# A gated two-layer transformer block with 34 experts on 8 cores: wider transfer rows, first keys without a split, a tiled first attention, middle results in PSUM, and a new order on every engine

## The chip, the cores and the metric

One Trainium2 chip, all 8 cores in one launch. Each core computes 4 of the 32 batch rows and needs nothing from the others. The metric is device time in microseconds of the slowest core, smaller is better. The profile is one execution on the slowest core, core 1.

## The reference, cut to what matters

`x` and `ctx` have shape (32, 128, 256), all fp32. Four steps follow each other, each on the layer-normed result of the one before and added to `x` under a tanh gate:

```python
x = x + tanh(g_xattn[0]) * attention0(ln(x), ctx, ctx)   # 8 heads of 32, keys and values are ctx itself
x = x + tanh(g_ffn[0])   * ffn0(ln(x))                   # relu(s*W1+b1)*W2 over 16 hidden, 64 channels
x = x + tanh(g_xattn[1]) * attention1(ln(x), ctx)        # 16 heads of 64, with q, k, v and out weights
x = x + tanh(g_ffn[1])   * moe(ln(x))                    # 32 experts, 8 per token, plus 2 shared ones
# moe: sc = sigmoid(h @ gate_w.T) + gate_bias; the best 4 of 8 groups by their two largest sc;
#      the 8 largest of those; weights = sigmoid / their sum * 2.5
#      sum over experts of (silu(h @ w_gate.T) * (h @ w_up.T) * weight) @ w_down.T, then the shared ones
```

## The kernel before

Five engines run lists of instructions written out by hand; they meet only at semaphores. Each engine takes its list strictly in order, so an instruction that waits holds all behind it. A core has four batches `b` of 128 tokens (two pairs `p`), and everything stays on the chip from the first load to the store.

Large products are made in `three_passes` (lines 60 to 64): each operand is split into a high part, rounded by ScalarE (`*_high`), and a low part, which GpSimd or VectorE subtracts (`*_low`); TensorE then multiplies high by high, high by low and low by high. TensorE has 8 PSUM banks of 128x512.

- **Loads** (SyncE): `x` in two pieces, `pack_a` (identity, head rows, gates), `ctxT` and `ctx` per pair in rows of 1 to 2 KB, the four attention weights (1 MB each, through two raw buffers), `pack_b`, then one 384 KB transfer per expert through three.
- **First attention** (`Attention0`): for each batch and each half `kk` of the features, keys masked for four heads (`mask_keys`, L463) are multiplied as 128x512 with the queries (L387); VectorE takes the maxima (L424), ScalarE the exponentials, TensorE transposes the probabilities (L402), VectorE and ScalarE copy them, and `values` (L412) multiplies with the probabilities as weights and 32 moving columns. `output` (L437) and `residual` (L455) end the batch on VectorE.
- **Between them** TensorE fills its time with units of `Projections` (`fill`): K, V of pair 0, K, V of pair 1, in 12 matmuls of 256 or 6 of 512 columns each; X (a transposition of normed rows) and Q follow once the dense layer is done.
- **Dense layer** (`ReluFfn`): for each pair 8 steps; ScalarE makes a hidden piece into SBUF (L567), VectorE adds it into a sum (`second_sums`, L578, L581). `last_product` (L550) needs all 8.
- **Second attention** (`Attention1`): 8 steps `u`: scores (L638, 64-row tiles), maxima (L689, one per bank), exponentials, normalising (L699), transposition (L646), values (L665, 64-column tiles), a three-pass output product, a residual (L717).
- **Router**: norm, transposition (L775), logits (L784), sigmoid on VectorE (L808, L810), then some 30 small VectorE instructions (`Routing`, L856 to L937), which work in SBUF and are spread over the first three experts.
- **Experts** (`Experts`): for each of 2 shared and 32 routed ones `gate_and_up` (12 matmuls of 512 columns), silu, product, split, `down` (12 of 256) and, for each of 4 batches, one VectorE add from the bank (`add`, L1042). The gate product of expert e+2 stands ahead of `down` of e. `store` writes the four batches from SyncE.

## Time and profile before

| | us |
|---|---|
| two runs | 276.65 and 295.77, median 286.21 |
| the profiled execution | 275.83 |
| its span on core 1, first to last instruction | 274.0 |
| spans of the 8 cores | 271.3 to 274.0 |
| busy on core 1: TensorE matmul | 248.3 (91%) |
| VectorE, ScalarE, GpSimd | 196.4, 147.3, 121.9 |
| chain that ended last: TensorE, VectorE, ScalarE | 68%, 18%, 5% |

The time of the profiled execution is 1.83 us longer than its span. Busy shares say little about a stage: TensorE is full from 140 to 268 us and has its idle time before and after that. A matmul's row in the timeline is longer than the distance to the next one, since matmuls overlap; in the chain of waits the rows hold only the part that counts.

### The profile page before, as it was taken

How to read it: one execution, taken by the hardware profiler on the slowest of the kernel's cores; microseconds unless marked ns; L12 is line 12 of the kernel's file. 1: busy time of each engine (PE TensorE's matmuls, PEld its weight loads, DVE VectorE, ACT ScalarE, POOL GpSimd, SP SyncE). 2: the span in 40 equal slices, each digit the busy share in tenths (PEclk: the TensorE clock that was granted, in tenths of full speed). 3: DMA queues.
4: the chain of work that ended last, by engine and by line, in shares of the span. 5: the costliest groups of instructions: out<-in, count | busy, mean ns of one | idle time of the engine just before them, and what ended most of it. 6: DMA issues, size and time to landing. Idle time of an engine off the chain costs nothing.

```text
span 274.0 us, 4757 instructions; the slowest of 8 cores (271.3 to 274.0 us)
## 1 busy us (share of the span) xinstructions
PE 248.3 (91%) x1672; PEld 214.5 (78%) x1672; DVE 196.4 (72%) x399; ACT 147.3 (54%) x388; POOL 121.9 (44%) x114
## 2 busy tenths in 40 slices
PE   0789998798798998996999999999999999999994
PEld 0358988678697887895778888888888888888893
DVE  2367568878468989946998666676686676776766
ACT  2789866174379888654145553453543544534420
POOL 2579993515300013529157964535435435345200
PEclk9999999999799999999999999999999999999999
DMA  6954400000040001103202442332332432321002
GB/s 151 300 186 157 152 4 2 0 0 0 2 173 2 2 0 57 48 16 89 83 0 66 131 148 67 110 109 67 113 91 85 115 78 97 115 65 52 0 0 77
DMA packets 7734, 20.64 MB, mean 75 GB/s; under 512 B 800, under 2 KB 2464, under 8 KB 7200
## 3 DMA queue, kind: packets, MB, share of 16 engines
q1 hardware_dynamic: 7712, 20.36, 24.0%
q8 instruction: 13, 0.21, 0.3%
q14 instruction: 9, 0.07, 0.1%
HBM read 19.83 MB, written 0.52 MB: 74 GB/s over the span
## 4 chain that ended last, share of the span: by engine, by line
PE 68%; DVE 18%; ACT 5%; issue 4%; DMA 2%; POOL 1%; DVEq 1%; SPq 0%; ACTq 0%
PE bank L62 19%; PE bank L63 18%; PE bank L64 18%; DVE a_update L581 3%; PE bank L387 3%; DVE probs L699 3%; DVE x_normed L172 2%; ACT probs L729 2%; DMA ctxT<-in_ctxT 2%; PE bank L638 2%; PE bank L646 2%; PE bank L402 1%; PE bank L412 1%; DVE x_resident L1042 1%; DVE a_oT_low L710 1%
## 5 line engine op out<-in xcount | busy, mean ns | idle before, releaser
L1008 POOL TENSOR_TENSOR w_low<-w_raw,w_high 128x768 fp32r<-128x768 f32 x34 | 63.1, 1858 | 53.6 <-ACT w_high L988 53.6
L1002 ACT ACTIVATE gu_high<-gu 128x512 fp32r<-128x512 f32 x34 | 21.5, 632 | 74.8 <-PE bank L64 62.1
L1042 DVE SCALAR_TENSOR_TENSOR x_resident<-bank,combine,x_resident 128x256 f32<-128x256 f32 x136 | 56.3, 477 | 0.0
L62 PE MATMUL bank<-hT_high,w_high 128*128 128x512 f32 (+1 forms) x144 | 55.4, 385 | 0.2 <-issue 0.2
L63 PE MATMUL bank<-hT_high,w_low 128*128 128x512 f32 (+1 forms) x144 | 54.9, 381 | 0.0
L64 PE MATMUL bank<-hT_low,w_high 128*128 128x512 f32 (+1 forms) x144 | 54.5, 379 | 0.0
L1018 DVE TENSOR_TENSOR gu<-silu,bank 128x512 f32<-128x512 f32 x34 | 23.4, 688 | 36.7 <-ACT silu L995 34.9
L62 PE MATMUL bank<-w_high,gu_high 128*128 128x256 f32 x136 | 38.5, 283 | 1.0 <-POOL gu_low L1027 0.7
L64 PE MATMUL bank<-w_low,gu_high 128*128 128x256 f32 x136 | 38.2, 281 | 0.0
L63 PE MATMUL bank<-w_high,gu_low 128*128 128x256 f32 x136 | 38.2, 281 | 0.0
L64 PEld LDWEIGHTS bank<-hT_low,w_high 128*128 128x128 f32 x144 | 27.0, 188 | 5.5
L62 PEld LDWEIGHTS bank<-hT_high,w_high 128*128 128x128 f32 x144 | 27.0, 188 | 5.2 <-DVE gu L1018 0.7
L63 PEld LDWEIGHTS bank<-hT_high,w_low 128*128 128x128 f32 x144 | 27.1, 188 | 3.9
L988 ACT ACTIVATE w_high<-w_raw 128x768 fp32r<-128x768 f32 x34 | 28.2, 836 | 0.0
L62 PEld LDWEIGHTS bank<-w_high,gu_high 128*128 128x128 f32 x136 | 25.5, 188 | 3.3 <-POOL gu_low L1027 1.6
L63 PEld LDWEIGHTS bank<-w_high,gu_low 128*128 128x128 f32 x136 | 25.5, 188 | 1.2
L64 PEld LDWEIGHTS bank<-w_low,gu_high 128*128 128x128 f32 x136 | 26.0, 191 | 0.0
L216 POOL TENSOR_TENSOR attn_w_low<-attn_w_raw,attn_w_high 128x512 fp32r<-128x512 f32 x16 | 20.6, 1305 | 10.5 <-ACT attn_w_high L211 10.3
L729 ACT ACTIVATE probs<-bank,a_minus_max 128x128 f32<-128x128 f32 x64 | 22.7, 406 | 2.0 <-DVE a_minus_max L689 2.0
L163 POOL TENSOR_TENSOR n_veps<-n_mv,eps 128x1 f32<-128x1 f32 x12 | 2.8, 236 | 45.1 <-DVE n_mv L154 45.0
L995 ACT ACTIVATE silu<-bank 128x512 f32<-128x512 f32 x34 | 20.2, 595 | 1.4 <-PE bank L64 1.4
L1027 DVE TENSOR_TENSOR gu_low<-gu,gu_high 128x512 fp32r<-128x512 f32 x26 | 17.7, 681 | 0.0
(148 smaller groups left out, 507.5 us busy)
## 6 DMA issues: line engine op xcount, KB each, us to landing
w_raw<-in_experts SPq DMA_DIRECT2D x34, 384.0 KB, 3.1
attn_w_raw<-in_attn_w SPq DMA_DIRECT2D x4, 1024.0 KB, 8.1
constants_b<-in_pack_b SPq DMA_DIRECT2D x1, 607.0 KB, 11.8
x_resident<-in_x SPq DMA_DIRECT2D x2, 256.0 KB, 3.7
ctxT<-in_ctxT SPq DMA_DIRECT2D x2, 256.0 KB, 6.1
ctx<-in_ctx SPq DMA_DIRECT2D x2, 256.0 KB, 7.1
out_x<-x_resident SPq DMA_DIRECT2D x4, 128.0 KB, 1.9
constants_a<-in_pack_a SPq DMA_DIRECT2D x1, 68.5 KB, 2.9
```

The costliest lines, as they stand in the source:

```text
L62: pe.matmul(out, ah, bh, start=first, stop=False)
L63: pe.matmul(out, al, bh, start=False, stop=False)
L64: return pe.matmul(out, ah, bl, start=False, stop=last)
L216: pool.tensor_tensor(self.l[c][:, at], self.raw[:, c % 2, at], self.h[c][:, at].bitcast(F32), ALU.subtract)\
L729: ins = act.activation(self.pr[:, par, hh, :], self.k.bank[2 * par + e][:, m * P:m * P + P], ACT.Exp, bias=self.nmax[:, par, m, e:e + 1], ...
L988: act.activation(self.wh[:, r, :], self.raw[:, e % RAW, :], ACT.Copy).then_inc(self.high_done, 1)
L995: act.activation(self.silu[:, e % 2], self.BG[e % 2][:], ACT.Silu).then_inc(s["silu_done"], 1)
L1002: act.activation(self.gh[:, e % 2], self.gu[:, e % 2], ACT.Copy).then_inc(s["hi_done"], 1)
L1008: pool.tensor_tensor(self.wl[:, r, :], self.raw[:, e % RAW, :], self.wh[:, r, :].bitcast(F32), ALU.subtract)\
L1018: dve.tensor_tensor(self.gu[:, e % 2], self.silu[:, e % 2], self.BU[e % 2][:], ALU.mult)\
L1027: eng.tensor_tensor(self.gl[:, e % 2], self.gu[:, e % 2], self.gh[:, e % 2].bitcast(F32), ALU.subtract)\
L1042: dve.scalar_tensor_tensor(xb, self.BY[e % 2][b // 2][:, b % 2 * D:b % 2 * D + D], self.router.comb[:, b, e:e + 1], xb, ALU.mult, ALU.add)\
```

## The change

- **Transfers.** `x`, `ctxT` and `pack_a` of a pair arrive in one transfer (`block0` with 1,160 and `block1` with 1,024 floats per partition), `ctx` in one; keys and values weights come in four halves, value half first, and are laid out by quarters.
- **First keys.** The K units of pair 0 multiply the raw fp32 weights and `ctxT` directly, 16 matmuls instead of 48 in place of three passes, and wait for no split.
- **First attention.** Scores use two 64-row tiles of 256 columns, into two pairs of banks (three single banks before); masks are made for two heads instead of four; the values product has `ctx` as 32-column weights and 128 moving columns, and its result is copied by ScalarE and transposed back (`copy_output`, `turned_back`, new). Its update stays in PSUM.
- **Dense layer.** Hidden pieces go to two PSUM banks instead of eight SBUF pieces; ScalarE waits for the sum two steps back.
- **Second attention.** One reduction over two banks for the maxima.
- **Routing** works with one operand in PSUM throughout, fewer instructions for the group scores.
- **Experts.** The two shared experts are accumulated into one pair of banks, and added once (4 adds fewer). `down` of expert 2 waits for the routing to be done. The last expert is split in halves, two adds of the one before it go over ScalarE and GpSimd, and stores go out on two queues.
- **Order.** All five lists are written out anew.

```diff
-            sp.dma_start(self.xs[:, pair, :], a["x"][pair].rearrange("b p d -> p b d")).then_inc(self.x_loaded[p], 16)
...
+        sp.dma_start(self.blocks[p][:], self.a[f"block{p}"][0]).then_inc(self.block_loaded[p], 16)
...
+        if kind == "K" and p == 0:
+            pe.wait_ge(k.block_loaded[0], 16)
+            pe.wait_ge(w.half_loaded[w.KEY][n // 2], 16)
...
+                    ins = pe.matmul(bank[:, j * 2 * P:(j + 1) * 2 * P], raw[:, kk, j * P:j * P + P],
+                                    k.ctxT(0)[:, kk].rearrange("p b t -> p (b t)"), start=kk == 0, stop=kk == K2 - 1)
...
-        pe.matmul(self.S[n % 3][:], self.qT[:, b, kk, :], self.keys[:, b, kk].rearrange("p j t -> p (j t)"),
-                  start=True, stop=True).then_inc(s["s_ready"], 1)
+        for g in range(2):
+            r = slice(g * 2 * DH0, (g + 1) * 2 * DH0)
+            ins = pe.matmul(self.S[n % 2][:, g * BANK:g * BANK + 2 * P], self.qT[r, b, kk, :],
+                            self.keys[r, b, kk].rearrange("p j t -> p (j t)"), start=True, stop=True)
...
-            pe.wait_ge(s["ov_copied"], b)
+            pe.wait_ge(s["added"], b)
...
-            ins = pe.matmul(self.BO[:, at], self.pT[:, b % 2, h, :], k.cv[:, b, at], start=True, stop=True)
+            ins = pe.matmul(self.BO[j * DH0:(j + 1) * DH0, kk * P:kk * P + P], k.cv[:, b, h * DH0:(h + 1) * DH0],
+                            self.pT[:, b % 2, h, :], start=True, stop=True)
+    def turned_back(self, pe, b):
+        pe.wait_ge(s["ot_copied"], b + 1)
+        for kk in range(K2):
+            ins = pe.transpose(self.BW[:, kk * P:kk * P + P], self.oT[:, kk, :], self.k.ca("ident"))
...
-        self.h = [proj.qT[:, 0], k.pr[:].rearrange("p i h t -> p (i h t)").rearrange("p (j t) -> p j t", t=2 * P)]
+        self.h = [k.bank[i][:, 0:2 * P] for i in range(2)]
...
+        if j >= 2:
+            act.wait_ge(s["g_step"][p], j - 1)
...
-        self.sc, self.comb = sb("scores", [P, NB, E]), sb("combine", [P, NB, NE])
+        self.sc, self.comb = self.k.bank[6][:, 0:NB * E].rearrange("p (b e) -> p b e", b=NB), sb("combine", [P, NB, NE])
...
+        if e == 2:
+            pe.wait_ge(self.routing.routed, 1)
...
+                               e >= 2 or (e == 0 and b % 2 == 0), e >= 2 or (e == 1 and b % 2 == 1))
```

TensorE's list at the start, before; `bank` is PSUM, `qT` holds the masked keys here, `ctxT` and `attn_w` are the context and the attention weights:

```order
L377 MATMUL bank<-constants_a,x_normed 128x128 x4
L387 MATMUL bank<-qT,a_qT 128x512
L377 MATMUL bank<-constants_a,x_normed 128x128 x2
L387 MATMUL bank<-qT,a_qT 128x512 x2
L377 MATMUL bank<-constants_a,x_normed 128x128 x2
L387 MATMUL bank<-qT,a_qT 128x512
L402 MATMUL bank<-constants_a,probs 128x128 x8
L387 MATMUL bank<-qT,a_qT 128x512
L412 MATMUL bank<-ctx,probsT 128x32 x8
```

and of the change (L310 is the first keys, L471 the new transposition back):

```order
L420 MATMUL banks<-block,x_normed 128x128 x2
L437 MATMUL banks<-qT,a_qT 128x256 x2
L310 MATMUL banks<-block,attn_w_raw 128x256 x4
L437 MATMUL banks<-qT,a_qT 128x256 x2
L420 MATMUL banks<-block,x_normed 128x128 x4
L310 MATMUL banks<-block,attn_w_raw 128x256 x4
L453 MATMUL banks<-block,probs 128x128 x8
L437 MATMUL banks<-qT,a_qT 128x256 x4
L463 MATMUL banks<-probsT,ctx 32x128 x8
L310 MATMUL banks<-block,attn_w_raw 128x256 x4
L471 MATMUL banks<-block,a_oT 128x128 x2
```

The first keys, which stood behind the scores of the third batch, now stand between the scores of the first.

VectorE's list in the dense layer's first pair, before (`a_update` holds the sums there, L321 copies a projection, L424 is the last but one maximum of the first attention):

```order
L578 TENSOR_SCALAR a_update<-qT,constants_b 128x256
L321 COPY v<-bank 128x512
L581 SCALAR_TENSOR_TENSOR a_update<-qT,constants_b,a_update 128x256 x3
L424 TENSOR_REDUCE a_minus_max<-bank 128x4
L437 SCALAR_TENSOR_TENSOR a_update<-bank,gates_tanh,a_inverse_sum 128x256
L455 TENSOR_TENSOR x_resident<-x_resident,a_update 128x256
L581 SCALAR_TENSOR_TENSOR a_update<-qT,constants_b,a_update 128x256
L321 COPY v<-bank 128x512
L448 COPY probsT<-bank 128x512
```

and of the change (`f_g` holds the sums):

```order
L505 SCALAR_TENSOR_TENSOR banks<-banks,gates_tanh,a_inverse_sum 128x256
L523 TENSOR_TENSOR block<-banks,block 128x256
L649 TENSOR_SCALAR f_g<-banks,constants_b 128x256
L652 SCALAR_TENSOR_TENSOR f_g<-banks,constants_b,f_g 128x256
L164 BN_STATS n_stats<-block 128x6
L166 BN_AGGR n_mv<-n_stats 128x2
L652 SCALAR_TENSOR_TENSOR f_g<-banks,constants_b,f_g 128x256
L516 COPY probsT<-banks 128x512
L652 SCALAR_TENSOR_TENSOR f_g<-banks,constants_b,f_g 128x256
L358 COPY v<-banks 128x512
```

All maxima of the first attention now stand ahead of the first sum, and each sum has its hidden piece in PSUM.

TensorE's list at the router (`w_high` is an expert's weight, `hT` the normed input), before:

```order
L64 MATMUL bank<-attn_w_low,a_oT_high 128x256
L784 MATMUL bank<-constants_b,hT 128x32 x4
L62 MATMUL bank<-hT_high,w_high 128x256
...
L64 MATMUL bank<-hT_low,w_high 128x256
L775 MATMUL bank<-constants_a,x_normed 128x128 x2
L784 MATMUL bank<-constants_b,hT 128x32 x4
L62 MATMUL bank<-hT_high,w_high 128x256
```

and of the change:

```order
L67 MATMUL banks<-hT_low,w_high 128x256
L857 MATMUL banks<-block,x_normed 128x128 x2
L866 MATMUL banks<-constants_b,hT 128x32 x6
L857 MATMUL banks<-block,x_normed 128x128 x2
L65 MATMUL banks<-hT_high,w_high 128x256
...
L67 MATMUL banks<-hT_low,w_high 128x256
L866 MATMUL banks<-constants_b,hT 128x32 x2
```

The third batch's transposition now also stands behind the last output product, and twelve expert matmuls stand between the fourth's transposition and its logits.

## Rows read from the trace of the kernel before

**Rows 1.** Windows of core 1: length, busy PE, PEld, DVE, ACT, POOL, clock, DMA.

```profile
0.00:22.00 22.00, 12.16 (x48) 7.03 (x49) 10.46 (x25) 13.98 (x49) 12.15 (x22) 1.00 0.66 198
22.00:72.00 50.00, 43.97 (x295) 38.78 (x294) 36.74 (x71) 29.90 (x79) 31.17 (x40) 1.00 0.12 43
72.00:122.00 50.00, 47.30 (x486) 42.34 (x485) 39.80 (x64) 37.89 (x158) 8.09 (x11) 0.97 0.13 41
122.00:140.00 18.00, 14.92 (x94) 12.29 (x94) 14.56 (x41) 6.73 (x12) 9.22 (x8) 1.00 0.23 66
140.00:268.00 128.00, 128.00 (x744) 112.50 (x742) 91.25 (x192) 58.76 (x92) 61.22 (x35) 1.00 0.27 81
268.00:274.00 6.00, 1.94 (x15) 1.54 (x13) 3.58 (x9) 0.00 (x0) 0.00 (x0) 0.91 0.26 87
```

**Rows 2.** Timeline of the start: start, length, engine, line, operation, count, idle before.

```profile
3.94 0.43 DVE L152 BATCH_NORM_STATS2 n_stats<-x_resident 128x6 f32<-128x256 f32 x1 [3.94 <-DMA x_resident<-in_x]
7.80 3.30 ACT L463 ACTIVATE qT<-ctxT,constants_a 128x256 f32<-128x256 f32 x8 [3.48 <-DMA ctxT<-in_ctxT]
...
9.56 2.07 PE L387 MATMUL bank<-qT,a_qT 128*128 128x512 f32 x2 [1.36 <-ACT qT L463]
```

**Rows 3.** The page's DMA issues: KB each, median us from issue to landing.

```profile
w_raw<-in_experts SPq DMA_DIRECT2D x34, 384.0 KB, 3.1
```

**Rows 4.** The chain of waits, TensorE pieces of both attentions: start, length, count.

```profile
17.34 0.86 PE bank L387 x2
18.20 1.87 PE bank L412 x16
...
22.33 0.44 PE bank L402 x4
...
91.61 1.09 PE bank L638 x16
...
95.74 1.02 PE bank L665 x16
```

**Rows 5.** Timeline of TensorE, four waits ahead of 72 us and the first key product.

```profile
22.52 0.37 PE L62 MATMUL bank<-ctxT_high,attn_w_high 128*128 128x256 f32 x1
...
42.37 0.63 PE L402 MATMUL bank<-constants_a,probs 128*128 128x128 f32 x4 [1.06 <-DVE a_update L437]
...
50.42 1.13 PE L550 MATMUL bank<-constants_b,a_update 128*128 128x256 f32 x4 [0.98 <-DVE a_update L581]
...
65.61 1.13 PE L550 MATMUL bank<-constants_b,a_update 128*128 128x256 f32 x4 [0.85 <-DVE a_update L581]
...
71.60 1.09 PE L275 MATMUL bank<-constants_a,x_normed 128*128 128x128 f32 x4 [1.99 <-DVE x_normed L172]
```

**Rows 6.** Timeline of VectorE, sums of the dense layer and the last norm.

```profile
48.86 1.51 DVE L581 SCALAR_TENSOR_TENSOR a_update<-qT,constants_b,a_update 128x256 f32<-128x256 f32 x1
...
61.49 4.07 DVE L581 SCALAR_TENSOR_TENSOR a_update<-probs,constants_b,a_update 128x256 f32<-128x256 f32 x5
...
124.38 1.88 DVE L172 TENSOR_SCALAR x_normed<-x_resident,n_mv,n_rstd 128x256 f32<-128x256 f32 x1 [0.93 <-POOL n_rstd L166]
```

**Rows 7.** The page's costliest groups: busy us, mean ns, idle before.

```profile
L1042 DVE SCALAR_TENSOR_TENSOR x_resident<-bank,combine,x_resident 128x256 f32<-128x256 f32 x136 | 56.3, 477 | 0.0
```

**Rows 8.** Window of core 1 behind the wait at 71.60; the clock is third from the end.

```profile
72.00:74.00 2.00, 2.00 (x16) 1.67 (x16) 0.00 (x0) 1.19 (x3) 0.00 (x0) 0.50 0.03 8
```

**Rows 9.** Timeline of TensorE and VectorE at the router.

```profile
126.32 0.44 PE L775 MATMUL bank<-constants_a,x_normed 128*128 128x128 f32 x2 [1.80 <-DVE x_normed L172]
...
128.49 1.50 DVE L808 TENSOR_SCALAR scores<-scores 128x128 f32<-128x128 f32 x1 [0.28 <-ACT scores L800]
...
139.69 0.38 PE L62 MATMUL bank<-w_high,gu_high 128*128 128x256 f32 x1 [0.37 <-POOL gu_low L1027]
```

**Rows 10.** Timeline of the end: the last adds and the stores.

```profile
268.36 3.22 DVE L1042 SCALAR_TENSOR_TENSOR x_resident<-bank,combine,x_resident 128x256 f32<-128x256 f32 x8
...
270.43 1.81 SPq L978 DMA_DIRECT2D out_x<-x_resident  x4
```

More of the change, by code:

```diff
@@ L8 @@
+import math
 from contextlib import ExitStack
@@ L1050, in gate_and_up @@
         pe.wait_ge(self.low_done, e + 1)
-        if e == 0:
-            pe.wait_ge(self.router.sem["lo_done"], end)
+        if e < 2:
+            for b in range(first, end):
+                pe.wait_ge(self.router.lo_done[b], 1)
             pe.wait_ge(self.a1.sem["exp_done"], 2 * self.a1.STEPS)
@@ L1316, in _ @@
-            router.shared_weights(dve)
-            a1.residual(dve, NB - 1)
-            dve.wait_ge(a1.sem["added"], NB)
-            norm3.moments(dve, NB - 1)
-            norm3.apply(dve, NB - 1)
-            router.low(dve, NB - 1)
-            router.sigmoid(dve)
-            routing.steps[0](dve)
-            for e in range(NE):
+            a1.copy_probs0(dve, 0)
+            a1.normalised(dve, 1)
+            a1.maxima(dve, 3)
+            proj.copy(dve, False, 25)
+            a1.copy_probs0(dve, 1)
```

1033 lines of the change are left out of this document (632 added, 401 removed).

## The prediction

> **What bounds the kernel now.** I read the windows first. TensorE is busy for all of the 128 us from 140 to 268 at a granted clock of 1.00, that is 2.4 GHz [rows 1]; this stage is the 34 experts, and the change takes no matmul column from it. What can be won is TensorE's idle time elsewhere: 22 - 12.16 = 9.8 us up to 22, 50 - 43.97 = 6.0 up to 72, 2.7 up to 122, 3.1 up to 140 and 6 - 1.94 = 4.1 at the end [rows 1], together 25.7. Then the timeline, for what each wait hangs on. The reader is to see four kinds: transfers at the start (the first score is at 9.56, because masks wait for `ctxT` until 7.80 [rows 2]); VectorE's work for the first attention and the dense layer, which TensorE waits for at 42.37, 50.42, 65.61 and 71.60 [rows 5]; the norm and the sigmoid ahead of the router and the first experts [rows 9]; adds and stores at the end [rows 10].
>
> The sum is made against the profiled execution, 275.8 us. It agrees with the lower of the two runs shown (276.65); their median, 286.2, lies halfway to one of 295.8, and nothing in this profile accounts for that one.
>
> **The start.** The first block is 594 KB. An expert's 384 KB land in 3.1 us [rows 3]; `x`, issued at 0.72, is there at 3.94; and the 836 KB that had to be there for the masks took until 7.80 [rows 2], a pace at which 594 KB would land at 5.8. So it lands between 3.9 and 5.8, and I take 4.8. Statistics, inverse deviation, norm, two transpositions and a copy behind it are some 3.1 us (7.1 from 3.94 would hold too, but there VectorE waited for the second half of `x`), so the first score starts at 7.9, 1.7 us earlier.
>
> **TensorE's work up to the second attention.** First keys: 48 matmuls of 256 columns at about 0.117 us are 5.6 us; now 16 in fp32. One fp32 product of 512 columns takes 0.86 [rows 4], so one of 256 takes 0.43 and the 16 take 6.9: +1.3. Scores: 8 times 0.86 now. The nearest row for two 64-row tiles is L638, 1.09 for 8 products of 128 columns [rows 4]; the same 1,024 columns at the full-array rate are 1.72, so pairs overlap to 0.64. That makes 0.55 per score and -2.5 in all; bounds 0.43 and 0.86. Values: four times 1.87; the nearest row is L665 with 64-column tiles, 1.02 for 8 products of 128 columns [rows 4]. With 32-column tiles it may be 0.5; I take 1.0: -3.4. Transposing back is 8 times 0.11 (0.44 for four [rows 4]): +0.9. A first matmul behind a row of another kind starts some 0.1 us late (L62 at 22.52 has a row of 0.37 where its followers have 0.28 [rows 5]), and there are about 22 such borders more: I take +1.0, bounds 0 and 2.2. Sum -2.7, between -7.5 and +0.5.
>
> The Trainium skill, TensorEngine Tiling (Array Packing), section Key Properties, says that changing the tiling mode drains TensorE, and its Gotcha 2 that column tiles exclude fast weight loads; both speak against this part of the change. If each of the 22 borders cost a drain of 0.4 us, the sum above would be 8 us worse. The trace does not show it: the pieces of L638 and L665 in the chain [rows 4] hold whatever a border costs, and both are shorter than at the full-array pace.
>
> TensorE was busy for 12.2 + 44.0 = 56.1 us up to 72 [rows 1]. With -2.7 that is 53.4; begun at 7 without any wait, it would be done at 60.4. So 11.6 us is the most that this part can give.
>
> **What VectorE allows.** The first keys now fill TensorE's waits between the first scores, instead of starting at 22.52 [rows 5]. That alone moves no chain. The chain is: 8 exponentials (ScalarE, 1.4 us each, with splits between them), then the dense layer, on VectorE. I followed the four lists by hand with the durations of before: all exponentials done at 32, first sum at 36.4, about where it was, since the new copy and transposition back (0.4 + 0.2 + hops of 0.1 per batch) and the two instead of three score buffers use up the earlier start. Behind it VectorE has 16 sums. They cost up to 1.51 with both inputs in SBUF, and 0.81 in the stretch at 61.49 [rows 6]; the expert add of the same shape with one input in a bank costs 0.477 over 136 instances, while GpSimd is at work beside it [rows 7]. So 16 at 0.55 with the hop: 8.8 us. With 8 copies at 0.6, 6 statistics at 0.6, 6 norms at 0.35, 6 residual steps at 0.45 and one split, that is 22.7 us; two waits for GpSimd's inverse deviation and two for the last product add 3.7. 36.4 + 26.4 = 62.8 for the normed rows of the second pair, which TensorE waited for until 71.60 [rows 5]. Gain 8.8. The wait there also halved the clock: 0.50 from 72 to 74 [rows 8], 1.2 GHz, and 16 score products took 3.1 us instead of 2.2. With a shorter wait half of that 0.9 goes: 0.4. **Together -9.2.** Least: nothing (below). Most: -11.6 and -0.9.
>
> ScalarE's wait for the sum two steps back costs nothing as long as it is ahead (0.56 per piece against 0.55 per sum); if not, the splits of the query weights behind it are late next, with some 8 us to spare. GpSimd's and SyncE's queues: query weights are split by about 46 and needed at 54.
>
> **Second attention.** TensorE is idle for 2.7 of 50 us [rows 1]. One maximum of 1,024 elements instead of two of 512 spares VectorE at most 0.1 per step, hidden. I take -0.8 from the order, bounds -2.5 and +2.
>
> **Router and routing.** Before, TensorE waited 1.80 for the last norm, which took 1.88 behind GpSimd's weight splits [rows 6, 9], and about 0.9 more around the logits. Now twelve expert matmuls (1.4), a transposition and logits (1.1) stand behind the last output product while residual, statistics, inverse deviation and norm (2.9) run: a wait of 0.8 is left. The sigmoid's first step, 1.50 [rows 9], becomes some 0.3 from PSUM, so the two waits of 0.5 ahead of `down` 0 and 1 (the second is at 139.69 [rows 9]) vanish. Sum -2.9, bounds -4 and 0. `down` of expert 2 now waits for the routing. From the first product on VectorE needs 12.7 us for routing, three products, and one add, TensorE has 14 us queued ahead: no wait, with 1.3 us to spare.
>
> **Experts and end.** 128 us stay. At the end 8 adds take 3.22 [rows 10]; now 7 follow the low part, half of the last `down` starts 0.4 earlier, and two queues share the stores, four of which now take 1.81 to issue [rows 10]. -0.9, bounds -2 and 0.
>
> **Sum:** -9.2 - 0.8 - 2.9 - 0.9 = -13.8; 275.8 - 13.8 = **262.0 us**. 2% of the time of before is 5.5 us, about what a measurement of this kernel can tell from no change.
>
> **Rivals.**
> - *TensorE becomes the bound everywhere:* every wait ahead of 140 goes. -11.6 - 0.9 - 2.5 - 3.6 - 1.5 = -20, **256**. For it: 25.7 us of idle time. Against it: VectorE's chain above is 2 us longer than TensorE's work.
> - *The first attention passes its gain on only in part:* the four batches pass one after another, since `transposed_probs` now waits for `added`, and first keys make the next score late. Then the first sum is 4 us later and the end at **266 to 270**.
> - *No gain ahead of 72:* VectorE, ScalarE and GpSimd hold each other. GpSimd's list has inverse deviations of the first attention between the key splits, and TensorE's fillers (K and V of the second pair) need those. A late residual then stops the fillers too. The first term is 0: **271.2**, no change.
> - *Slower:* the denser TensorE does not keep its clock. Place: all from about 60 us on. Price: the two runs of before lie 19.1 us apart; if that were a lower clock over the 128 us of the experts, it is 15%, and over the 200 us from 60 to the end 30 us: **292**. It decides from 20 us lost on, that is when the lower clock holds for over 130 us. Against it: 1.00 in every window from 74 on, with TensorE full for 128 us [rows 1].
>
> The Trainium skill, TensorE: Matmul & The Clock Gate, section Seeing it yourself, has the rule behind this last one: with three cores of a die in dense matmuls the clock goes to 13/16. By that figure the experts' 128 us would be 30 us longer (an estimate from the page); the profiled execution does not show it.
>
> **Chances.** The forecast, 257.5 to 266.5: 0.58. All waits gone, 254 to 257.5: 0.11. Part of it, 266.5 to 270.3: 0.16. No gain ahead of 72, 270.3 to 281.3: 0.10. Slower: 0.05. So faster by over 2% has 0.85, within 2% 0.10, slower 0.05. The range 255.5 to 270 leaves out some 0.2: it reaches from the first rival to the second.
>
> **What would show it.** First score near 8 us, first-key rows between scores, L437 near 0.55 and L463 near 1.0 for 16; sums L652 at 0.48, never above 0.6; the second `last_product` near 57 and the normed rows of the second pair near 63; clock 1.00 there; `down` of expert 2 without a wait; TensorE full from about 126 on. Wrong it would be if the first sum starts after 40, if L437 or L463 do not overlap, or if the experts' stage is longer than 128 us.

## The result, and the profile after

The changed kernel takes **262.47 us** (median of nine runs, 261.42 to 263.13); the kernel before takes 276.3 beside it, and the ratio is 0.949 (95% interval 0.947 to 0.951). Some executions of any of these kernels run slower, with one die at a lower granted clock than the other, and whole times are compared without them. The forecast was 262.0. The total agrees, but it is made up of other parts than forecast: less was won ahead of the second attention, and more in it and behind it.

The profiled execution took 262.67 us, its span on core 7 is 260.4. The page of the changed kernel, busy time and the chain that ended last:

```profile
PE 241.3 (93%) x1680; PEld 208.9 (80%) x1680; DVE 181.3 (70%) x384; ACT 147.4 (57%) x389; POOL 122.2 (47%) x114
...
PE 84%; DVE 6%; POOL 2%; DMA 2%; issue 2%; ACT 1%; DVEq 1%; POOLq 0%
```

TensorE's share of the chain went from 68% to 84%, VectorE's from 18% to 6%. The windows, cut at the same places of the work as in [rows 1] (length, busy PE, PEld, DVE, ACT, POOL, clock, DMA):

```profile
0.00:22.00 22.00, 12.33 (x69) 8.27 (x70) 10.61 (x24) 12.43 (x38) 10.89 (x21) 1.00 0.64 198
22.00:68.00 46.00, 41.51 (x282) 33.69 (x281) 31.75 (x72) 31.10 (x88) 28.85 (x38) 0.96 0.13 47
68.00:113.00 45.00, 43.88 (x471) 39.56 (x470) 36.65 (x55) 38.67 (x158) 12.05 (x12) 1.00 0.18 54
113.00:128.00 15.00, 15.00 (x107) 13.93 (x106) 10.83 (x40) 6.63 (x12) 8.19 (x8) 1.00 0.17 51
128.00:256.00 128.00, 127.51 (x751) 112.56 (x750) 89.75 (x191) 58.54 (x94) 61.13 (x36) 1.00 0.27 81
256.00:260.40 4.40, 1.06 (x10) 0.86 (x8) 1.74 (x5) 0.00 (x0) 1.04 (x2) 1.00 0.36 119
```

The experts still take 128 us. From 113 to 128 TensorE has no idle time on this core, where [rows 1] had 3.1 us between 122 and 140. The timeline of the places that answer to [rows 2], [rows 5] and [rows 9] (start, length, engine, line, operation, idle before):

```profile
6.80 0.43 DVE L164 BATCH_NORM_STATS2 n_stats<-block 128x6 f32<-128x256 f32 x1 [6.80 <-DMA block<-in_block]
...
10.33 1.23 PE L437 MATMUL banks<-qT,a_qT 64*128 64x256 f32 x4 [0.61 <-DVE a_qT L478]
...
46.78 1.02 PE L617 MATMUL banks<-constants_b,f_g 128*128 128x256 f32 x4
...
53.83 0.63 PE L300 MATMUL banks<-block,x_normed 128*128 128x128 f32 x4 [1.65 <-DVE x_normed L184]
...
115.65 0.41 DVE L184 TENSOR_SCALAR x_normed<-block,n_mv,n_rstd 128x256 f32<-128x256 f32 x1 [0.93 <-POOL n_rstd L178]
...
118.74 0.30 DVE L891 TENSOR_SCALAR banks<-banks 128x128 f32<-128x128 f32 x1 [0.96 <-ACT banks L883]
```

The core shown has its first score later than before (10.33 against 9.56). It is one of the late ones: cores differ by over 2 us there. So the comparisons below go by the median over the eight cores of a profiled execution, at six marks read from each core's timeline of TensorE ("X1" is the transposition of the second pair's normed rows ahead of the second attention, at 71.60 in [rows 5]):

| us | first score | last product, pair 0 | X1 | last output product | `down` 0 | `down` 1 |
|---|---|---|---|---|---|---|
| before | 9.6 | 50.6 | 71.5 | 121.4 | 134.7 | 139.2 |
| changed | 9.1 | 45.8 | 66.0 | 111.2 | 122.4 | 126.6 |
| changed, measured again | 9.3 | 45.8 | 65.8 | 111.0 | 122.2 | 126.3 |
| block alone (e1) | 10.0 | 46.3 | 67.4 | 112.6 | 123.6 | 127.8 |
| norm alone (e2) | 9.2 | 45.9 | 63.5 | 108.7 | 119.6 | 123.8 |
| scores untiled (e3) | 9.0 | 47.0 | 68.0 | 113.2 | 124.3 | 128.5 |
| values untiled (e4) | 9.2 | 48.3 | 68.2 | 113.5 | 124.9 | 129.0 |
| pieces in SBUF (e5) | 9.3 | 46.2 | 67.8 | 113.0 | 124.2 | 128.4 |
| routing in SBUF (e6) | 9.0 | 45.1 | 66.1 | 111.3 | 122.3 | 128.6 |
| old order in the second attention (e7) | 9.1 | 45.8 | 66.2 | 115.2 | 130.7 | 134.8 |
| first keys split (e8) | 9.0 | 54.1 | 74.7 | 119.9 | 131.0 | 135.2 |
| norm alone and copy early (e9) | 9.1 | 45.4 | 64.0 | 109.2 | 120.1 | 124.3 |
| the same, blocks first (e10) | 9.0 | 45.5 | 64.1 | 109.3 | 120.5 | 124.6 |

Before, 1.4 us of expert products stood ahead of the last output product that now stand behind it. With these moved, the gain is 5.5 us up to X1, 3.3 in the second attention and 3.9 from there to `down` 1; from `down` 1 to the last product both kernels take 128.9, and the end is 0.5 shorter. Sum 13.2, and the whole times are 13.8 apart.

### The profile page after: what moved, and what is told of

It reads as the page before. It is cut to its first block, busy times and chain, and to the rows that moved or that the text cites. A ratio compares the mean times of both kernels' runs of the same rounds, so it can differ in the third digit from the quotient of the medians.

```text
span 260.4 us, 4792 instructions; the slowest of 8 cores (257.9 to 260.4 us)
## 1 busy us (share of the span) xinstructions
PE 241.3 (93%) x1680; PEld 208.9 (80%) x1680; DVE 181.3 (70%) x384; ACT 147.4 (57%) x389; POOL 122.2 (47%) x114
## 4 chain that ended last, share of the span: by engine, by line
PE 84%; DVE 6%; POOL 2%; DMA 2%; issue 2%; ACT 1%; DVEq 1%; POOLq 0%
PE banks L65 22%; PE banks L67 21%; PE banks L66 21%; PE banks L310 3%; PE banks L743 3%; PE banks L712 3%; PE banks L724 3%; DMA block<-in_block 2%; PE banks L437 2%; DVE x_normed L184 1%; POOL attn_w_low L239 1%; POOL n_rstd L178 1%; DVE block L1158 1%; PE banks L453 1%; PE banks L420 1%
## 5 line engine op out<-in xcount | busy, mean ns | idle before, releaser
L1158 DVE SCALAR_TENSOR_TENSOR block<-banks,combine,block 128x256 f32<-128x256 f32 x130 | 54.0, 477 | 1.6 <-PE banks L67 1.6
L67 PE MATMUL banks<-hT_low,w_high 128*128 128x512 f32 (+1 forms) x144 | 54.9, 381 | 0.0
L66 PE MATMUL banks<-hT_high,w_low 128*128 128x512 f32 (+1 forms) x144 | 54.7, 380 | 0.0
L65 PE MATMUL banks<-hT_high,w_high 128*128 128x512 f32 (+1 forms) x144 | 54.4, 378 | 0.0
L65 PE MATMUL banks<-w_high,gu_high 128*128 128x256 f32 x136 | 38.1, 280 | 0.5 <-DVE block L1158 0.5
L66 PE MATMUL banks<-w_high,gu_low 128*128 128x256 f32 x136 | 37.8, 278 | 0.0
L67 PE MATMUL banks<-w_low,gu_high 128*128 128x256 f32 x136 | 37.8, 278 | 0.0
L67 PEld LDWEIGHTS banks<-hT_low,w_high 128*128 128x128 f32 x144 | 27.1, 188 | 4.8
L66 PEld LDWEIGHTS banks<-hT_high,w_low 128*128 128x128 f32 x144 | 27.0, 188 | 4.3
L65 PEld LDWEIGHTS banks<-hT_high,w_high 128*128 128x128 f32 x144 | 27.0, 188 | 4.1
L239 POOL TENSOR_TENSOR attn_w_low<-attn_w_raw,attn_w_high 128x512 fp32r<-128x512 f32 x16 | 20.6, 1296 | 11.6 <-ACT attn_w_high L234 11.5
## 6 DMA issues: line engine op xcount, KB each, us to landing
attn_w_raw<-in_attn_kv SPq DMA_DIRECT2D x4, 512.0 KB, 11.6
```

The lines of the kernel that those rows point to most:

```text
L65: pe.matmul(out, ah, bh, start=first, stop=False)
L66: pe.matmul(out, al, bh, start=False, stop=False)
L67: return pe.matmul(out, ah, bl, start=False, stop=last)
L239: pool.tensor_tensor(self.l[c][:, at], self.raw[:, c % 2, at], self.h[c][:, at].bitcast(F32), ALU.subtract)\
L1158: dve.scalar_tensor_tensor(xb, self.outputs(e, b), self.router.comb[:, b, e:e + 1], xb, ALU.mult, ALU.add)\
```

## Experiments

The first four ran on a chip on which the kernel before takes 287.6 to 288.7 us (290.9 is the median with its slower executions), and the changed kernel was not run there. The granted clock of 2.4 GHz is not kept there while the experts run. The windows of e2:

```profile
68.00:113.00 45.00, 45.00 (x468) 40.96 (x467) 36.02 (x58) 36.84 (x154) 14.00 (x16) 1.00 0.17 54
...
128.00:150.00 22.00, 22.00 (x115) 19.64 (x114) 11.78 (x26) 9.65 (x16) 15.36 (x10) 0.81 0.25 75
150.00:240.00 90.00, 90.00 (x467) 79.56 (x467) 57.40 (x117) 39.05 (x60) 36.21 (x20) 0.86 0.29 88
```

From 68 to 113 us the clock is 1.00 here too, and no core falls to 0.81 before 123.7, so the marks can be set beside those of the other chips: the second attention takes 45.2 us in each of the four. Their whole times can be compared with each other only; what their expectations say of the whole against the changed kernel was not tested.

**The changed kernel again**, as the reference of its chip for e5, e7 and e8.

> The changed kernel once more, unaltered, so that the others have it beside them on the same chip. Ratio to the kernel before 0.945 to 0.955, as measured first; the normed rows of the second pair at a median of 66.0 us over the cores, the second attention 45.2 us long. If a run of the kernel before stands near 276 us it takes about 262.5; where the experts of both get a lower granted clock, as in the runs of the first four experiments (290.9 for the kernel before), near 276 to 278.

261.9 us, ratio 0.949 (0.943 to 0.955), and marks within 0.3 us of the first execution's: as expected.

**e1, is the first block late because of the transfers behind it?**

```diff
             k.load_block(sp, 0)
+            sp.wait_ge(k.block_loaded[0], 16)
             k.load_block(sp, 1)
```

> SyncE waits until the first block has landed before it issues any other transfer. Theory (the block is late because seven transfers issued right behind it share the 16 DMA engines with it): it lands near 5.0 us instead of 6.8, as its 580 KB would at the pace of an expert's 384 KB in 3.1 us, and the first score starts near 8.5 us instead of 10.33 on the core shown, under 8.3 on the others. The second block and the key weights come 3 to 4 us later, so the second pair's masks and the first keys are later by as much; the whole gains at most 1 us and may lose 1. Rival (the eight cores together, or a fixed latency, set the landing): the block lands at 6.3 or later, the first score moves by less than 0.5 us and the whole is 2 to 4 us slower.

The block landed between 4.25 and 5.21 us on all eight cores, against 4.62 to 6.84 in the changed kernel and up to 6.97 to 7.12 in e2, e3 and e4 on this same chip (mean 4.75 against 5.6 to 5.8). So the transfers behind it did delay it, by 1 us in the mean and by some 2 us on half of the cores. The first score was at 8.8 to 11.6, not 8.3. VectorE's list has the statistics of the third batch, which wait for the second block, ahead of the copy of the first queries, as core 3 shows:

```profile
5.21 0.43 DVE L164 BATCH_NORM_STATS2 n_stats<-block 128x6 f32<-128x256 f32 x1 [5.21 <-DMA block<-in_block]
...
9.97 0.43 DVE L164 BATCH_NORM_STATS2 n_stats<-block 128x6 f32<-128x256 f32 x1 [2.64 <-DMA block<-in_block]
...
10.57 0.39 DVE L478 COPY a_qT<-banks 128x256 f32<-128x256 f32 x1
```

X1 came 1.4 us later; 275.6 us. The theory held for the landing and missed what is queued behind the second block.

**e2, what the two norms beside GpSimd's splits cost.**

```diff
             norm2.inverse_deviation(pool, 0)
+            pool.wait_ge(norm2.xn_ready, 2)
             w.low(pool, 2, 3)
```

> GpSimd, once it has given the inverse deviations of the first pair ahead of the second attention, waits until VectorE has normed both batches before it goes on with the splits of the query weights. Theory (these two norms take 2.68 us instead of 0.75 because a split runs on GpSimd beside them, and TensorE's waits of 1.8 and 1.1 us and the lower granted clock from 56 to 59.5 follow from that): the norms take under 0.9 us, the transpositions start near 52.0 instead of 53.8, the low clock there goes, the normed rows of the second pair are there near 65.5 to 66.5 instead of 67.8, and the whole is 1.3 to 2.5 us faster. Rival (VectorE's sums and ScalarE's pieces bound this stretch anyway): the two norms are short, but the end moves by less than 0.5 us.

VectorE's timeline in the changed kernel and, below, in e2, with GpSimd's split beside it:

```profile
50.94 2.60 POOL L239 TENSOR_TENSOR attn_w_low<-attn_w_raw,attn_w_high 128x512 fp32r<-128x512 f32 x2
51.01 2.68 DVE L184 TENSOR_SCALAR x_normed<-block,n_mv,n_rstd 128x256 f32<-128x256 f32 x2 [0.55 <-POOL n_rstd L178]
```

```profile
50.57 0.73 DVE L184 TENSOR_SCALAR x_normed<-block,n_mv,n_rstd 128x256 f32<-128x256 f32 x2 [0.56 <-POOL n_rstd L178]
51.38 2.53 POOL L239 TENSOR_TENSOR attn_w_low<-attn_w_raw,attn_w_high 128x512 fp32r<-128x512 f32 x2 [0.85 <-DVE x_normed L184]
...
51.57 0.60 PE L300 MATMUL banks<-block,x_normed 128*128 128x128 f32 x4
```

Two norms of 0.37 us each had taken 2.68, because a split on GpSimd began 0.07 us ahead of them. The clock went with it. The window behind the wait in the changed kernel, first on core 7, most of it at the lower level of 1.2 GHz, then on core 1, which kept 2.4 GHz, and last in e2:

```profile
56.00:60.00 4.00, 4.00 (x13) 3.14 (x12) 2.74 (x5) 2.36 (x5) 2.10 (x3) 0.57 0.00 0
```

```profile
56.00:60.00 4.00, 4.00 (x24) 3.49 (x24) 2.87 (x6) 3.49 (x8) 1.69 (x2) 1.00 0.00 0
```

```profile
56.00:60.00 4.00, 4.00 (x33) 3.89 (x32) 2.63 (x6) 2.45 (x5) 2.92 (x4) 1.00 0.02 4
```

X1 is 2.5 us earlier, at 63.5, and 272.8 and 274.3 us are the shortest times of the four: confirmed at this mark, at the upper end. The eight cores tell the two effects apart. From the last product of pair 0 to X1 the six cores of the changed kernel that fell to 0.50 need 21.0 to 21.1 us, the two that did not (cores 1 and 4) 19.4 and 19.5, and all eight of e2 17.5 to 17.6. So the norms themselves are worth 1.9 us, and the clock that fell behind them 1.6 more on most cores.

**e3 and e4, the two tiled products.** e3 multiplies over all 128 rows, so that it leaves out the separation of two groups of heads and computes something else; e4 goes back to the untiled values product and leaves out `copy_output` and `turned_back`.

```diff
-            r = slice(g * 2 * DH0, (g + 1) * 2 * DH0)
+            r = slice(0, P)
```

```diff
-            kk, j = divmod(h, 4)
-            ins = pe.matmul(self.BO[j * DH0:(j + 1) * DH0, kk * P:kk * P + P], k.cv[:, b, h * DH0:(h + 1) * DH0],
-                            self.pT[:, b % 2, h, :], start=True, stop=True)
+            at = slice(h * DH0, h * DH0 + DH0)
+            ins = pe.matmul(self.BO[:, at], self.pT[:, b % 2, h, :], k.cv[:, b, at], start=True, stop=True)
```

> The two matmuls of each score of the first attention contract over all 128 rows instead of 64 rows each (the scores are then sums over two groups of heads, so the numbers are not the reference's). Theory (the two 64-row tiles overlap, which saves TensorE 0.3 us per score): a score takes 0.86 to 0.9 us instead of 0.55 to 0.6, eight of them 2.4 us more of TensorE's time, but of this only the first few lie on VectorE's and ScalarE's chain, so the first sum of the dense layer is 0.5 to 1.5 us later and the whole 0.5 to 1.5 us slower. Rival (tiling pays nothing): no change in the rows. Rival (each score's time counts in full): 2.5 us slower.

> The values product of the first attention is made as in the kernel before: eight products with 32 moving columns, the probabilities as the held operand, no copy of the result and no transposing back. Theory (the tiled form saves TensorE's time, 0.6 for 16 rows and 0.22 for turning back against 1.87 us, but its copy and its second product lengthen the chain of a batch by some 0.9 us): the two nearly cancel, the first sum moves by less than 1 us either way, and the whole stays within 1 us. Rival (the tiled form is what the gain ahead of the second attention comes from): 3 to 4 us slower.

TensorE's rows: first the changed kernel (two scores, then eight value products), then e3 (two scores), then e4 (eight value products):

```profile
20.05 1.13 PE L437 MATMUL banks<-qT,a_qT 64*128 64x256 f32 x8
21.11 0.65 PE L463 MATMUL banks<-probsT,ctx 128*32 128x128 f32 x16
```

```profile
20.52 1.89 PE L437 MATMUL banks<-qT,a_qT 128*128 128x256 f32 x8
```

```profile
22.17 1.97 PE L463 MATMUL banks<-ctx,probsT 128*128 128x32 f32 x16
```

Tiling saves 0.76 us per two scores and 1.3 per batch of values. The last product of pair 0, a mark ahead of which no core's clock fell, came 1.2 us later in e3, of 8 x 0.38 = 3.0 that TensorE needs more, and 2.5 later in e4, of 4 x 1.3 - 4 x 0.22 = 4.3. (At X1 it is 2.0 and 2.2, but that median also moves with the number of cores that fell to 0.50: six in the changed kernel, five in e3, three in e4.) The first sum is 1.3 later in e3, as expected, and 2.2 later in e4, where less than 1 was expected. So about half of TensorE's added time is passed on: its work counts ahead of X1, beside VectorE's chain.

**e5, the pieces in SBUF instead of PSUM.**

```diff
-        self.h = [k.bank[i][:, 0:2 * P] for i in range(2)]
...
+        self.h_all = sb("f0_h", [P, 2, 2 * P])
+        self.h = [self.h_all[:, i, :] for i in range(2)]
```

> The pieces that ScalarE hands to VectorE's 16 sums stand in two buffers of SBUF instead of in two banks of PSUM, in the same order and with the same two-deep exchange. Theory (a sum with both inputs in SBUF shares the way to SBUF with GpSimd and waits while GpSimd works; with one in a bank it never waits): sums 0.48 us where GpSimd is idle and up to 1.5 us beside its splits, 2 to 4 us more in all, the normed rows of the second pair 1 to 3 us later than in the changed kernel, the whole 1 to 3 us slower. Rival (the place of the input doesn't matter in this order): sums stay under 0.6 and the time within 0.5 us.

Measured 265.6 us, 3.7 more than the changed kernel on the same chip (261.9), X1 2.0 us later. A sum from a bank is 0.48 us in every row of the changed kernel; here (VectorE's timeline):

```profile
41.23 0.47 DVE L653 SCALAR_TENSOR_TENSOR f_g<-f_h,constants_b,f_g 128x256 f32<-128x256 f32 x1
42.22 1.79 DVE L653 SCALAR_TENSOR_TENSOR f_g<-f_h,constants_b,f_g 128x256 f32<-128x256 f32 x2
...
60.46 3.77 DVE L653 SCALAR_TENSOR_TENSOR f_g<-f_h,constants_b,f_g 128x256 f32<-128x256 f32 x5
```

The stretches of [rows 6] come back, and X1 is later by what was expected: confirmed there. The whole is not: 3.7 us is more than the 3 expected. Four cores of the profiled execution, the slowest one among them, have the slower pace of the experts that the last section describes, which takes them 1.5 us more; in the changed kernel on this chip two have it.

**e6, the routing in SBUF.** The sigmoid's values and seven small tiles are allocated in SBUF; same order.

```diff
-        self.sc, self.comb = self.k.bank[6][:, 0:NB * E].rearrange("p (b e) -> p b e", b=NB), sb("combine", [P, NB, NE])
+        self.sc, self.comb = sb("scores", [P, NB * E])[:].rearrange("p (b e) -> p b e", b=NB), sb("combine", [P, NB, NE])
...
-            t = k.bank[bank][:, at:at + math.prod(shape)]
+            t = sb(f"route{bank}_{at}", [P, math.prod(shape)])[:]
```

> The sigmoid's values and the small intermediate results of the routing stand in SBUF instead of in two PSUM banks; the order is unchanged. Theory (what the banks buy is that VectorE's small steps do not wait for GpSimd's splits of expert weights; before, one such step took 1.50 us instead of 0.3): one or two of the small steps, those beside a split on GpSimd, take 1 to 1.8 us, so that a gated product comes 1 to 2 us later and TensorE waits up to 1 us ahead of the first down products; the whole 0.3 to 1.5 us slower. Rival (the new order has put enough work of TensorE's in front): the steps are longer but nothing waits for them, no change within 0.5 us.

268.0 us, a ratio of 0.970 (0.967 to 0.972), some 5.8 more than 0.949 would give on that chip: more than either theory. From `down` 0 to `down` 1 it takes 6.3 us on every core instead of 4.2. The two comparisons of the routing, in the changed kernel and in e6:

```profile
122.50 0.42 DVE L979 TENSOR_TENSOR greater<-banks,group_score 128x256 f32<-128x256 f32 x1
122.84 0.42 DVE L980 TENSOR_TENSOR banks<-banks,group_score 128x256 f32<-128x256 f32 x1
```

```profile
122.81 1.44 DVE L979 TENSOR_TENSOR greater<-route,group_score 128x256 f32<-128x256 f32 x1
124.17 2.06 DVE L980 TENSOR_TENSOR route<-route,group_score 128x256 f32<-128x256 f32 x1
...
128.60 0.50 PE L65 MATMUL banks<-hT_high,w_high 128*128 128x512 f32 x1 [1.33 <-DVE gu L1127]
```

That is the stretched step of [rows 9] again (1.50). The rest of the loss, 3.5 us, is in the experts (132.3 us from `down` 1 to the last product instead of 128.7): see the last section. Routing in PSUM is therefore worth some 2.1 us by its steps; that the experts' pace changed with the addresses belongs to no theory here.

All of e2, e5 and e6 show one thing in this case's rows: a VectorE instruction that reads one input from PSUM keeps its time beside GpSimd, one with two inputs in SBUF (or an fp32 scalar operation from SBUF to SBUF, like the norm) may wait for it. The Trainium skill, SBUF — State Buffer, section Who interferes with whom, says the same, and that the one that starts first holds the shared ports for its whole instruction: the 0.07 us in e2 agree with that. The recorded starts do not settle it to the last hundredth: in the kernel before, a norm recorded 0.01 us ahead of its split was stretched as well (its rows stand in the next section).

**e7, the order of the second attention.** All four lists between X1 and the router's first split go back to the old order (some 200 lines; a cut from TensorE's part):

```diff
+            a1.transposed_probs(pe, 3)
             a1.scores(pe, 6)
-            a1.transposed_probs(pe, 4)
             a1.values(pe, 3)
             router.transposed(pe, 0)
+            a1.transposed_probs(pe, 4)
```

> The second attention in the order of the kernel before on all four engines, with everything else as changed (one maximum of 1,024 elements per step too). Theory A (the order gives most of the 4.5 us by which that stage became shorter, since the transposed probabilities no longer follow at once on the score products, and VectorE's normalisation has a product of TensorE's to hide under): from the normed rows to the last output product 48 to 49 us instead of 45.2, TensorE waits for VectorE's normalisation again, 3 to 4 us slower. Theory B (the granted clock of 0.50 at its start and the two normalisations that GpSimd's splits stretched made the kernel before slow, and both are gone with the shorter wait ahead of it): 45.5 to 46.5 us, under 1.5 us slower, unless the stretched normalisations of 2.8 us come back with the old places of the two splits (then 47).

273.6 us against 261.9. From X1 to the last output product 48.9 us instead of 45.2: theory A. These 3.7 us are all of the 3.3 that the stretch gained in like terms. The half clock of [rows 8] is not among them: only cores 1 and 2 fell to 0.50 there in the kernel before. The windows of that stretch, from X1 to the last output product, before on core 0 and on core 1 and in the changed kernel on core 7:

```profile
70.78:120.52 49.74, 46.32 (x485) 41.29 (x486) 39.82 (x64) 37.81 (x158) 8.04 (x11) 1.00 0.13 41
71.60:121.93 50.33, 47.63 (x485) 42.67 (x486) 39.80 (x64) 37.82 (x158) 8.02 (x11) 0.97 0.13 41
67.80:113.00 45.20, 44.08 (x471) 39.76 (x472) 36.65 (x55) 38.67 (x158) 12.05 (x12) 1.00 0.18 54
```

Six cores took 49.7 us at full clock and two 50.3, so the half clock cost 0.6 us where it came, and next to nothing in the median. In e7 TensorE waits for the normalisation again, one of them stretched by a split, and, behind the stage, for the last norm (VectorE, then TensorE, core 3):

```profile
99.46 2.84 DVE L780 TENSOR_TENSOR probs<-probs,a_inverse_sum 128x1024 f32<-128x1024 f32 x1
...
121.55 1.88 DVE L184 TENSOR_SCALAR x_normed<-block,n_mv,n_rstd 128x256 f32<-128x256 f32 x1 [2.77 <-POOL n_rstd L178]
```

```profile
102.35 1.09 PE L724 MATMUL banks<-block,probs 128*128 128x128 f32 x8 [0.75 <-DVE probs L780]
...
123.49 0.44 PE L857 MATMUL banks<-block,x_normed 128*128 128x128 f32 x2 [2.94 <-DVE x_normed L184]
```

From the last output product to `down` 0 another 4.3 us are lost (15.5 instead of 11.2), which I had not expected. The rows name two causes. One is GpSimd's list: it has the split of the router's input ahead of the last inverse deviation again, and the first expert split right behind it (core 3):

```profile
120.01 0.73 POOL L908 TENSOR_TENSOR hT_low<-hT,hT_high 128x256 fp32r<-128x256 f32 x1 [6.89 <-ACT hT L876]
...
121.48 3.65 POOL L1117 TENSOR_TENSOR w_low<-w_raw,w_high 128x768 fp32r<-128x768 f32 x2
```

So the norm waits 2.77 us for its inverse deviation and is then stretched to 1.88, and TensorE waits 2.94. The other is the clock behind that wait, which falls to 0.50 on all eight cores (core 3):

```profile
124.00:128.00 4.00, 4.00 (x23) 4.00 (x22) 1.11 (x3) 1.62 (x4) 1.13 (x1) 0.57 0.61 197
```

That is 1.7 us lost in this window. The places of GpSimd's splits belong to the order of this stage, and the router pays for them; a run with these places alone was not made. By the medians 8.5 of the 11.7 us are there at `down` 1. The rest is on the slowest cores: core 3 has the slower pace of the experts and ends 1.5 us later behind its last product, core 5 falls to 0.50 more often than the others.

**e8 and e11, the first keys.** e8 undoes the native product in the changed kernel, in its places, with the key weights loaded and split first; e11 makes it alone in the kernel before.

```diff
         if kind == "K" and p == 0:
-            pe.wait_ge(k.block_loaded[0], 16)
-            pe.wait_ge(w.half_loaded[w.KEY][n // 2], 16)
...
+            pe.wait_ge(w.low_done[w.KEY], n + 1)
+            pe.wait_ge(w.ctx_low_done, 1)
```

> The keys of the first pair are made in three passes from split weights again, in the places that the native product has in the order; the key weights are loaded and split ahead of the value weights for it. Theory (what the native product gives is not TensorE's time, of which it costs 1.3 us more, but that it needs no split, so that it can stand between the first scores): the first fill waits for two splits of context and weights on GpSimd, near 16 instead of 13.3 us, the following score and all behind it are 2 to 4 us later, and the whole 2 to 4 us slower. Rival (GpSimd's splits are quick enough, and TensorE gets 1.3 us back): no slower than the changed kernel.

> The kernel before with the first keys alone made by native fp32 products, in their old places in the order (the query weights' transfer waits for them). Theory (the native product pays only through the order that it allows): TensorE's work grows by 0.2 to 0.3 us per unit and 1.3 in all, the wait for the split at 22.5 us goes, but the scores and probabilities before it hold the fills there anyway: between 0.5 us faster and 1.5 us slower than the kernel before. Rival (the key split was what held the first attention up): 2 to 4 us faster by itself.

e8: 271.3 us, 9.4 more than the changed kernel, X1 8.9 later; a miss in size. TensorE waited 2.23 us for the first split at 14.62, as expected, and then 4.77 at 33.25 for the value weights, whose last split GpSimd now ends at 33.15:

```profile
14.62 0.58 PE L65 MATMUL banks<-ctxT_high,attn_w_high 128*128 128x256 f32 x1 [2.23 <-POOL attn_w_low L239]
...
33.25 0.76 PE L65 MATMUL banks<-attn_w_high,ctxT_high 128*128 128x512 f32 x1 [4.77 <-issue]
```

Behind this second wait all eight cores fall to 0.50, and four of them a second time ahead of X1. So part of the 9.4 us is the clock.

In e11 the product is the same as that of the change; `sp.wait_ge(self.projection_ready, 4)` is added ahead of the load of the query weights, which overwrites the raw keys. e11: 286.6 us, a ratio of 1.039 (1.035 to 1.043), outside both theories. The raw key weights must now stay until the last key unit, so the query weights are loaded at 33.03 instead of 20.38 (core 0), and ScalarE's list has their first split ahead of a copy that TensorE's next unit needs:

```profile
33.03 0.80 SPq L205 DMA_DIRECT2D attn_w_raw<-in_attn_w  x2
37.83 0.63 ACT L213 ACTIVATE attn_w_high<-attn_w_raw 128x512 fp32r<-128x512 f32 x1 [9.94 <-DMA attn_w_raw<-in_attn_w]
38.37 0.58 ACT L330 ACTIVATE kT<-bank 128x512 f32<-128x512 f32 x1
...
39.00 0.79 PE L62 MATMUL bank<-attn_w_high,ctxT_high 128*128 128x512 f32 x1 [6.06 <-ACT kT L330]
```

Around that wait the clock is at 0.50 for some 7 us or more on all eight cores. So e11 does not price the native product; it prices its insertion into an order not made for it. e8 has the same flaw. What the native product is worth by itself stays open; both runs show only that it cannot be taken out or put in without the order that goes with it.

**e9 and e10, a better kernel.** e9 is e2 with VectorE's copy of a value product put ahead of two sums; e10 also lets SyncE wait for the first block after it has issued both.

```diff
+            proj.copy(dve, False, 13)
             ffn.second_sums(dve, 1, 0)
             ffn.second_sums(dve, 1, 1)
-            proj.copy(dve, False, 13)
```

> The changed kernel with two edits: GpSimd waits for VectorE's norms of the first pair ahead of the second attention, as in the second experiment, and VectorE copies the value product behind them ahead of the first two sums of the second half of the dense layer instead of after them. Theory (TensorE is the bound from 52 us to the normed rows of the second pair once the norms are quick, so each of its waits there counts in full): the 2.5 us of the second experiment, and of the remaining wait of 1.05 us for that copy 0.4 to 0.9 us more: normed rows of the second pair at a median of 62.6 to 63.1 us, the whole 2.9 to 3.5 us faster than the changed kernel, near 259 us where that takes 262. Rival (the sums are the bound): the copy's edit gives nothing or costs 0.5 us, the whole gains 2.5 or less.

> The kernel of the run beside it with one more edit: SyncE issues both blocks, and the other transfers only when the first block has landed. Theory (on the four cores where the first block comes at 6.4 to 6.8 us instead of 4.7 the transfers queued by all cores slow it; with 1.1 MB a core outstanding instead of 3.9 it comes near 5.3 to 5.8 there): first score near 8.8 to 9.2 on those cores and 8.1 to 8.5 on the others, while the weights of keys and values come 3 us later, still ahead of their use or up to 1 us late: the slowest core 0 to 1 us faster. Rival (as in the first experiment, what is issued later arrives too late, here the first key weights): the first keys start 1 to 2 us later and the whole is 0.5 to 1.5 us slower.

In e10 the line `sp.wait_ge(k.block_loaded[0], 16)` stands behind the second block instead of ahead of it.

e9: 260.2 us (259.6 to 260.8), ratio 0.942 (0.939 to 0.944), against 0.949 (0.947 to 0.951) of the changed kernel: 2 us faster than it, and less than the 2.9 to 3.5 expected. From the last product of pair 0 to X1 it takes 18.6 us, e2 17.6: the copy's edit costs about 1 us there, so the rival held: the sums are the bound. e10: 261.8 us, 0.948 (0.945 to 0.951), 1.7 us slower than e9 on the same chip. Its theory missed; the size is near its rival's, but the first keys start at 11.0 to 14.1 us against 11.0 to 13.7 in e9 and not 1 to 2 us later, so what costs the 1.7 us stays open. The block landed at 4.5 to 4.7 us on four cores and still at 6.3 to 6.7 on the others: two blocks of 1.1 MB together are enough to delay the first. e2 alone was not timed on a chip that keeps its clock; by its marks it would be 0.5 to 1 us ahead of e9.

## Why the prediction was right in its total, and where it was wrong

That 262.0 stands beside 262.5 is partly luck. The mechanisms were named rightly (VectorE's chain ahead of the second attention, the norm and the sigmoid at the router), but 3.3 us too much were counted up to X1, and 2.1 and 1.0 too little in the two stages behind it.

- **The start, forecast -1.7, measured -0.5** (median first score 9.6 to 9.1). Both parts were mis-sized: the block landed at 4.62 to 6.84, mean 5.7, instead of 4.8, since I had taken the pace of a transfer that is alone on its queue (e1: 4.25 to 5.21 when it is alone); and from its landing to the first score pass 3.5 us, not 3.1. In the sum this counts only through the first sum of the dense layer, at 37.2 (median) instead of 36.4.
- **TensorE's work, forecast -2.7, measured -2.0** (busy up to X1 for 53.5 us instead of 55.5, medians of the cores). In e2, where the clock is kept, it is 51.7, so -3.8 without the low clock. The mis-sized term is the values product: eight take 0.65 us, not 1.0, which makes the forecast sum -4.1. Scores at 0.56 and first keys at 0.43 us were right. No drain of 0.4 us at a border can be seen: a score's rows of L437 take 0.70 at 16.22, and transpositions of another tiling begin 0.64 after their start. The drain that the prediction weighed did not decide here.
- **Up to X1, forecast -8.8 (the other 0.4 of its -9.2 was for the clock behind X1), measured -5.5.** The failed step is "6 norms at 0.35": two of them took 2.68 together, beside a split. From the first sum to X1 I had forecast 26.4 us; 28.8 came, and 26.1 in e2, which takes the stretch away. So the rest of that chain was right, the sums among it (0.48 each, never stretched; e5 shows that this is PSUM's doing). The trace of the kernel before had the warning, on core 1, a norm and GpSimd's splits beside it:

```profile
47.48 1.45 DVE L172 TENSOR_SCALAR x_normed<-x_resident,n_mv,n_rstd 128x256 f32<-128x256 f32 x1
47.49 2.60 POOL L216 TENSOR_TENSOR attn_w_low<-attn_w_raw,attn_w_high 128x512 fp32r<-128x512 f32 x2 [0.81 <-ACT attn_w_high L211]
```

- **The clock behind X1** was 1.00 as forecast, but there was less to win than the core read had shown: only two of the eight cores had fallen to 0.50 there, for 0.6 us. In its place six cores of the changed kernel fell to 0.50 ahead of X1, for 1.6 us each.
- **Second attention, forecast -0.8 (with the 0.4 for the clock -1.2), measured -3.3:** outside its own bounds. I had read 2.7 us of idle time in [rows 1] as the most that the order could give. That was core 1, which counts as busy at a clock of 0.50; core 0 was idle for 49.74 - 46.32 = 3.4 us of the stretch, and 45.20 - 44.08 = 1.1 are left in the changed kernel. That is 2.3 of the gain; the rest lies in time that both windows count as busy, and how is not shown. e7 gives 3.7 for the order.
- **Router and routing, forecast -2.9, measured -3.9.** The wait of 0.8 for the last norm, which I left, did not appear on six cores and was 0.4 on two; the rest as forecast (sigmoid step 0.30, norm 0.41, `down` 0, 1 and 2 without a wait). e6 and e7 show what it hangs on: 2.1 us on PSUM, and 4.3 on the order, 1.7 of these by the clock.
- **Experts, forecast 0, measured 0. End, forecast -0.9, measured -0.5.**
- **The rivals.** "The first attention passes its gain on only in part" came true in its size ahead of X1 (3.3 us less than forecast), but by another mechanism than the one that I gave, and the later stages made up for it. TensorE was nearer to being the bound ahead of X1 than I had it: e3 and e4 pass on about half of TensorE's added time. The slower rival's clock exists: on the chip of the first four experiments the experts ran at 0.81 in one window and 0.86 in the next, but the mean clock of a core over the whole kernel is 0.91 to 0.96 there for most executions of the kernel before too, so it is the chip's and not the change's. The Trainium skill, TensorE: Matmul & The Clock Gate, section Seeing it yourself, gives 13/16 for dense matmuls on three cores of a die. The window at 0.81 agrees; the profiled executions on the other chips stayed at 1.00 with all eight cores dense, so in this case that level is seen on one chip only.

## What to carry to other kernels

When a change removes a stretched instruction, list every instruction of the same kind that is left (two SBUF inputs, or fp32 from SBUF to SBUF, beside GpSimd): the next one on the path is stretched instead, and one wait in GpSimd's list can be worth 2 us. A wait of TensorE's can cost more than its length, since the granted clock may fall behind it: 1.9 us of stretched norms cost 3.5 us here on six cores of eight. So read the idle time and the clock of every core before taking a bound from one of them. And undoing or adding one part of a change that comes with its own order measures the collision (9 and 11 us here, for a product that costs TensorE 1.3 us more than what it replaces), not the part.

## What was not expected of the hardware

- The experts' pace has steps. One expert takes 4.133 us on most cores and 4.180 on one to four of the eight in the kernels that kept their clock, constant through the whole stage and with the same matmuls; e6, in which the routing and some addresses in SBUF and PSUM differ, has 4.23 on seven cores and 4.22 on the eighth, which is 2.5 us over 25 experts. What sets it stays open.
- TensorE's first rows are slow at a printed clock of 1.00: L437 takes 1.23 us for one score twice before 13.4 us, and 0.70 from 16.2 on; before, two rows of L387 took 2.07 at 9.56 [rows 2] and 1.02 later. The factor is near that between the two clock levels, so the printed clock may leave the start out; that is not shown.
- A 580 KB transfer that is issued first lands later because of what is issued behind it, by 1 us in the mean and unequally: near 4.6 us on some cores, up to 6.8 on others.
